# Row maxima of cross-attention scores from 32-row products in three row tiles

### Which function is being tuned?

```python
x = x + _L0_attn_ref(_layernorm(x), Wq, Wk, Wv, Wo)
x = x + _L0_xattn_ref(_layernorm(x), ctx, ...)
x = x + _L0_ffn_ref(_layernorm(x), Wr, Wg, Wu, Wd)
...
# cross-attention, 16 heads of 16
q = rms_norm(linear(x, q_w, q_b), norm_q_w)
k = rms_norm(linear(ctx_txt, k_w, k_b), norm_k_w)
v = linear(ctx_txt, v_w, v_b)
# k_img, v_img in the same way from the image rows
scores = einsum('bqhd,bkhd->bhqk', q, k) / sqrt(16)
out = einsum('bhqk,bkhd->bqhd', softmax(scores), v)   # text + image
return linear(out_txt + out_img, o_w, o_b)
```

### What does the change do?

The products for the maxima use only the queries' first part, against the keys' first and second part: 32 rows in place of 112. A new tile QM holds these 32 rows three times, in row ranges 0, 32 and 64 on; the order of the parts in KS is changed so that its rows 0 to 95 hold the keys' first and second part three times. Consecutive products take row tiles 0, 32 and 64 in turn. A new step "qm" makes QM: 12 products for 4 heads, in three column tiles, and one ScalarE copy. "qx" stays for the scores, but is moved to later places. The maxima that belong to a step are all put behind its "pv" (end), where a part of them was before between "st" and "pv" (mid). Two small tiles of the router move into another tile to make room.

```diff
@@ -61,10 +61,14 @@
 XSTEP = NPH * KT_TILES
 
 
-PARTS = [(0, 0), (1, 0), (2, 0), (0, 1), (1, 1), (0, 2), (1, 2)]
-QSLOT = [(0, 3), (3, 5), (5, 7)]
+PARTS = [(0, 0), (1, 0), (0, 1), (1, 1), (0, 2), (1, 2), (2, 0)]
+QPAIR = [(0, 2), (2, 4), (4, 6)]
+QLAST = 6
 NPART = len(PARTS)
 KROWS = XD * NPART
+TILE = 2 * XD
+NTILE = 3
+MROWS = TILE * NTILE
 XROWS = KROWS + 2
 MAXN = N_TXT // 3
 MAX_CHUNKS = [(0, MAXN), (MAXN, MAXN), (2 * MAXN, MAXN), (N_TXT, N_IMG)]
@@ -194,10 +198,10 @@
         ev += context.next() + behind.get(i, [])
     while context.after:
         ev += context.next()
-    ev += [("o", 1, 0), ("o", 1, 1), ("v", NSTEP - 1), ("qx", 0, 0), ("qx", 0, 1)]
-    ev += [("o", 1, 2), ("qx", 0, 2), ("qx", 0, 3)] + some(8) + [("o", 1, 3)] + some(4) + [("x1", 1)]
-    ev += some(5) + [("xa", 1)] + some(2) + [("xT", 1)] + some(2) + [("q", 1), ("qsq", 1)]
-    ev += some(len(early)) + [("mred", 0), ("mpost", 0), ("qr", 1), ("wd", 0), ("wd", 1), ("wrd",), ("xb", 0), ("xb", 1)]
+    ev += [("o", 1, 0), ("o", 1, 1), ("v", NSTEP - 1), ("qm", 0, 0), ("qm", 0, 1)]
+    ev += [("o", 1, 2)] + some(7) + [("o", 1, 3)] + some(5) + [("x1", 1)] + some(3) + [("qx", 0, 0), ("qx", 0, 1)]
+    ev += some(3) + [("xa", 1)] + some(3) + [("xT", 1)] + some(3) + [("q", 1), ("qsq", 1)]
+    ev += some(len(early)) + [("mred", 0), ("qm", 0, 2), ("qm", 0, 3), ("mpost", 0), ("qr", 1), ("wd", 0), ("wd", 1), ("wrd",), ("xb", 0), ("xb", 1)]
 
 
     mid = {s: [] for s in range(XSTEP)}
@@ -206,12 +210,12 @@
         s0, s1 = max(0, KT_TILES * (ph - 1) - 3), KT_TILES * ph - 3
         units = maxima(ph)
         for i, e in enumerate(units):
-            at, part = divmod(i * (s1 - s0) * 3 // len(units), 3)
-            (mid if part == 0 else end)[s0 + at].append(e)
+            end[s0 + i * (s1 - s0) // len(units)].append(e)
         end[s1 - 1] += [("mred", ph)]
         end[s1] += [("mpost", ph)]
-    for at, steps in ((2, [("qx", 1, 0), ("qx", 1, 1)]), (4, [("qx", 1, 2), ("qx", 1, 3)])):
-        end[at] += steps
+    for at, e in ((1, ("qx", 0, 2)), (2, ("qx", 0, 3)), (4, ("qm", 1, 0)), (5, ("qm", 1, 1)), (6, ("qx", 1, 0)), (7, ("qx", 1, 1)),
+                  (11, ("qm", 1, 2)), (12, ("qm", 1, 3)), (14, ("qx", 1, 2)), (15, ("qx", 1, 3))):
+        mid[at].append(e)
     for ph in range(NPH - 1):
         mid[KT_TILES * (ph + 1) + 2] += [("otr", ph)]
     for at, steps in ((30, [("atr", 0)]), (32, [("oproj", 0)]), (33, [("ln3", 0)]), (35, [("cT", 0)])):
@@ -243,8 +247,8 @@
 SCHEDULE = schedule()
 
 
-MISC1 = dict.fromkeys(("ct", "kv", "kt", "xT", "q", "qx", "mx", "mpost"), (6, 7))
-MISC3 = dict.fromkeys(("mx", "mpost", "xT", "q", "qx", "otr", "atr", "oproj", "cT"), (4, 5, 7))
+MISC1 = dict.fromkeys(("ct", "kv", "kt", "xT", "q", "qm", "qx", "mx", "mpost"), (6, 7))
+MISC3 = dict.fromkeys(("mx", "mpost", "xT", "q", "qm", "qx", "otr", "atr", "oproj", "cT"), (4, 5, 7))
 BANKS = [MISC1 | dict.fromkeys(("xt", "ak", "aq", "vt", "v"), (4, 5)) | {"s": (0, 1), "t": (2, 3)},
          MISC1 | {"v": (4,), "o": (5,), "s": (0, 1), "t": (2, 3), "mx": (0, 1, 2, 3)},
          MISC3 | {"st": (0, 2), "gu": (0, 2), "router": (7,), "dn": (4, 5)}]
@@ -314,6 +318,7 @@
         xn = sb("xn", [P, NT, D])
         qraw = sb("qraw", [P, NT, D])
         qres = xn
+        QM = sb("QM", [MROWS, 2, 2, 4, P], BF16)
         qparts = sb("qparts", [P, NT, NH, NPART, XD], BF16)
         sumsq_q = sb("sumsq_q", [P, NT])
         q_rstd = sb("q_rstd", [P, NT])
@@ -385,8 +390,7 @@
             w3p = [sb(f"w3p{k}", [P, 2, 3, FT, F], F32R, stack=sc) for k in range(W_OWN)] + w3p
             logit = sb("logit", [P, NT, E], stack=sc)
             prob = sb("prob", [P, NT, E], stack=sc)
-            beats = sb("beats", [P, NT, E, E], stack=sc)
-            ties = sb("ties", [P, NT, E, E], stack=sc)
+            beats, ties = (junk[:, i * NT * E * E:(i + 1) * NT * E * E].rearrange("p (t i j) -> p t i j", t=NT, i=E) for i in range(2))
             rank = sb("rank", [P, NT, E], stack=sc)
             gate = sb("gate", [P, NT, E], stack=sc)
             top = sb("top", [P, NT], stack=sc)
@@ -693,6 +697,15 @@
                         mm = pe.matmul(dst[0:KROWS, h * P:(h + 1) * P], qparts[:, u, 4 * g + h, :, :].rearrange("p i d -> p (i d)"),
                                        identb[:, :], start=True, stop=True)
                     mm.then_inc(done, 1)
+                elif kind_ == "qm":
+
+                    u, g = arg
+                    pe.wait_ge(q_parts, 3 * u + 1)
+                    for h in range(4):
+                        for r in range(NTILE):
+                            mm = pe.matmul(dst[TILE * r:TILE * (r + 1), h * P:(h + 1) * P], qparts[:, u, 4 * g + h, 0:2, :].rearrange("p i d -> p (i d)"),
+                                           identb[:, :], start=True, stop=True, skip_group_check=True, tile_position=(0, TILE * r))
+                    mm.then_inc(done, 1)
                 elif kind_ == "mx":
 
                     ph, h, c = arg
@@ -700,10 +713,11 @@
                     g = 2 * half + h // 4
                     if (h % 4, c) == (0, 0):
                         pe.wait_ge(ks_loaded[g], 16 * NPART)
-                        wait_read(pe, "qx", qt, g)
+                        wait_read(pe, "qm", qt, g)
                     k0, kn = MAX_CHUNKS[c]
-                    pe.matmul(dst[:, 0:kn], QS[0:KROWS, g, h % 4, qt * P:(qt + 1) * P], KS[half][0:KROWS, h // 4, h % 4, k0:k0 + kn],
-                              start=True, stop=True).then_inc(done, 1)
+                    r = TILE * ((NCHK * h + c) % NTILE)
+                    pe.matmul(dst[:, 0:kn], QM[r:r + TILE, ph % 2, h // 4, h % 4, :], KS[half][r:r + TILE, h // 4, h % 4, k0:k0 + kn],
+                              start=True, stop=True, tile_position=(r, 0)).then_inc(done, 1)
                 elif kind_ == "mpost":
                     pe.wait_ge(mneg_ready, arg[0] + 1)
                     pe.transpose(dst[0:2 * HH, 0:P], mneg[:, :], ident[:, :]).then_inc(done, 1)
@@ -879,10 +893,14 @@
                 elif kind_ == "qr":
 
                     u = arg[0]
-                    for i, (s0, s1) in enumerate(QSLOT):
+                    for i, (src_, dst_) in enumerate(((0, QLAST), (2, 3), (4, 5))):
                         act.wait_ge(q_parts, 3 * u + i + 1)
-                        act.activation(qparts[:, u, :, s0 + 1:s1, :],
-                                       qparts[:, u, :, s0:s0 + 1, :].to_broadcast([P, NH, s1 - s0 - 1, XD]), ACT.Copy).then_inc(q_copied, 1)
+                        act.activation(qparts[:, u, :, dst_, :], qparts[:, u, :, src_, :], ACT.Copy).then_inc(q_copied, 1)
+                elif kind_ == "qm":
+                    u, g = arg
+                    wait_full(act, *e)
+                    act.activation(QM[:, g // 2, g % 2, :, :], src[0:MROWS, :].rearrange("p (h n) -> p h n", h=4),
+                                   ACT.Copy).then_inc(done, 1)
                 elif kind_ == "qx":
                     u, g = arg
                     wait_full(act, *e)
@@ -1072,12 +1090,12 @@
                     if u == 0:
                         dve.wait_ge(kind_rows, 32)
                     dve.wait_ge(q_root, u + 1)
-                    part = [qparts[:, u, :, s0, :] for s0, _ in QSLOT]
+                    part = [qparts[:, u, :, s0, :] for s0, _ in QPAIR]
                     raw = qraw[:, u, :].rearrange("p (h d) -> p h d", d=XD)
                     res = qres[:, u, :].rearrange("p (h d) -> p h d", d=XD)
                     link(dve.scalar_tensor_tensor(out=qraw[:, u, :], in0=qraw[:, u, :], scalar=q_rstd[:, u:u + 1], in1=norm_q[:, :],
                                                   op0=ALU.mult, op1=ALU.mult))
-                    dve.tensor_copy(part[0], raw).then_inc(q_parts, 1)
+                    dve.tensor_copy(qparts[:, u, :, 0:2, :], raw.unsqueeze(2).to_broadcast([P, NH, 2, XD])).then_inc(q_parts, 1)
                     dve.wait_ge(q_parts, 3 * u + 1)
                     link(dve.tensor_tensor(res, raw, part[0], ALU.subtract))
                     dve.tensor_copy(part[1], res).then_inc(q_parts, 1)
```

### Where does the old version spend its time?

The page is one execution under the profiler, slowest core; times in us unless marked ns, Lnnn a source line. Parts: engine busy times, 40 slices in busy tenths (PEclk is TensorE's granted clock), DMA queues, the critical chain, the costliest instruction groups (busy, mean ns, idle before and its releaser), DMA issues.

```text
span 286.4 us, 5632 instructions; the slowest of 8 cores (282.1 to 286.4 us)
## 1 busy us (share of the span) xinstructions
PE 232.6 (81%) x2252; PEld 169.9 (59%) x2252; DVE 154.9 (54%) x368; ACT 134.7 (47%) x266; POOL 65.4 (23%) x89
## 2 busy tenths in 40 slices
PE   1399999996889669762789999999799942999992
PEld 0166665675768457320455566666467621999992
DVE  4132247528862651888559879878811026175543
ACT  0222233376962143640486586585568852342320
POOL 5000230141320220131088342000049064000000
PEclk9999999999999999995599999999989965699999
DMA  6999960000005999999534130160003300000001
GB/s 152 213 277 278 324 144 1 1 0 2 0 2 102 121 120 120 121 126 110 127 104 112 41 74 2 41 184 0 3 4 111 114 0 0 2 0 2 0 2 37
DMA packets 18776, 22.73 MB, mean 79 GB/s; under 512 B 2395, under 2 KB 15388, under 8 KB 18750
## 3 DMA queue, kind: packets, MB, share of 16 engines
q1 hardware_dynamic: 18750, 22.37, 38.6%
HBM read 16.24 MB, written 0.26 MB: 58 GB/s over the span
## 4 chain that ended last, share of the span: by engine, by line
PE 64%; DVE 20%; issue 5%; DMA 4%; ACT 3%; POOL 1%; SPq 1%; DVEq 0%; ACTq 0%
PE psum L555 13%; PE psum L741 9%; PE psum L662 8%; PE psum L723 7%; PE psum L560 6%; PE psum L705 6%; PE psum L642 5%; DVE xmax L1091 4%; DVE copied L1095 4%; DMA ks_made<-in_L_xattn_v_b 3%; PE psum L632 2%; DVE PA L1008 2%; DVE ks_wq L1053 1%; PE psum L622 1%; DVE OT L1014 1%
## 5 line engine op out<-in xcount | busy, mean ns | idle before, releaser
L903 ACT ACTIVATE PX<-psum 128x1024 f32<-128x1024 f32 (+1 forms) x52 | 53.2, 1023 | 26.6 <-PE psum L723 26.0
L1091 DVE TENSOR_REDUCE xmax<-psum 128x1 f32<-128x448 f32 (+1 forms) x104 | 53.3, 556 | 16.4 <-PE psum L705 15.8
L741 PE MATMUL psum<-PX,Vc 128*17 128x128 f32 (+1 forms) x896 | 35.8, 283 | 1.0 <-ACT PX L903 0.6
L1246 POOL TENSOR_TENSOR w3p<-w,w3p 128x512 fp32r<-128x512 f32 x24 | 29.9, 1272 | 10.0 <-ACT w3p L921 9.5
L662 PE MATMUL psum<-ks_made 128*128 128x512 f32 (+2 forms) x56 | 26.5, 632 | 5.3 <-DMA ks_made<-in_L_xattn_v_b 4.8
L555 PE MATMUL psum<-XT,w3p 128*128 128x256 f32 x192 | 26.7, 300 | 1.0 <-issue 1.0
L741 PEld LDWEIGHTS psum<-PX,Vc 128*17 128x17 f32 (+1 forms) x896 | 20.6, 99 | 10.8 <-issue 6.8
L555 PEld LDWEIGHTS psum<-XT,w3p 128*128 128x128 f32 x192 | 25.8, 208 | 1.3 <-issue 1.3
L1241 POOL CAST w3p<-w 128x1536 fp32r<-128x1536 f32 x6 | 8.8, 1472 | 60.7 <-PE psum L723 38.0
L705 PE MATMUL psum<-ks_wq,QS 112*128 112x448 bf16 x64 | 19.8, 355 | 2.9 <-DVE xmax L1091 2.9
L705 PE MATMUL psum<-ks_made,QS 112*128 112x448 bf16 x64 | 18.7, 346 | 2.9 <-DVE xmax L1091 1.8
(11 more groups left out here) (153 smaller groups left out, 359.2 us busy)
## 6 DMA issues: line engine op xcount, KB each, us to landing
ks_made<-kp SPq DMA_DIRECT2D x14, 200.1 KB, 9.9
ks_wq<-kp SPq DMA_DIRECT2D x14, 200.1 KB, 22.0
ks_wq<-in_L_attn_Wq SPq DMA_DIRECT2D x4, 512.0 KB, 10.6
wo<-in_L_attn_Wo SPq DMA_DIRECT2D x1, 2048.0 KB, 13.3
w<-in_L_ffn_Wg SPq DMA_DIRECT2D x8, 256.0 KB, 3.2
w<-in_L_ffn_Wu SPq DMA_DIRECT2D x8, 256.0 KB, 3.9
w<-in_L_ffn_Wd SPq DMA_DIRECT2D x8, 256.0 KB, 5.0
ctxk<-in_ctx SPq DMA_DIRECT2D x1, 768.0 KB, 14.1
```

Of the source, the lines that this page charges most:

```text
L741: mm = pe.matmul(OBv[32 * r:32 * r + VW, v // (MIX + 1), gg * P:(gg + 1) * P], Vc[0:kn, v, HH * half + h, :], PX[0:kn, s % XP_RING, gg, r ...
L903: act.activation(PX[0:kn, s % XP_RING, :, :], psum[0:kn, b:b + 2, :], ACT.Exp, scale=float(XD) ** -0.5).then_inc(done, 1)
L1091: dve.tensor_reduce(xmax[:, ph, h, c:c + 1], src[:, 0:MAX_CHUNKS[c][1]], X_AXIS, ALU.max).then_inc(done, 1)
L1246: ins = pool.tensor_tensor(w3p[ex][:, 1, j, :, :], w3[:, ex % W_RAW, j, :, :], w3p[ex][:, 0, j, :, :].bitcast(F32), ALU.subtract)
```

### How long did it take before?

| | before |
|---|---|
| time, median of 3 runs | 289.5 us (289.15 to 316.8) |
| the profiled execution: its time | 288.25 us |
| its span, slowest core | 286.4 us (cores 282.1 to 286.4) |
| PE busy | 232.6 us, 81% |
| DVE busy | 154.9 us, 54% |
| ACT busy | 134.7 us, 47% |
| POOL busy | 65.4 us, 23% |
| mean granted clock of the cores | 0.939 to 0.958 |

### Did it help?

The kernel now needs 4.4% more time.

The change made the kernel slower: 302.89 us against 289.5 us before, a ratio of 1.044 with a 95% interval of 1.038 to 1.050. The profiled execution took 300.98 us, and its cores span 290.1 to 298.9 us (282.1 to 286.4 before). Some executions, of this kernel and of the others, had the cores of a die at a lower clock and took longer (315.21 and 317.12 us here): the medians in this text include them, the ratios leave them out.

What follows compares the result with a forecast made beforehand. The prediction took TensorE as the bound where cross-attention steps and row maxima share the engines (busy 29.15 of 30 us). Its terms: 289.5 - 11 + 1 + 2 = 281.5 us, between 276 and 288.5.

Steps and rivals of the forecast that it cites:

- A step loses 0.3 us, and 36 steps 11 us.: Cross-attention steps with row maxima: three maxima products side by side take about 0.2 us, not 0.5, saving 11 us.
- I count 2 us: Cross-attention steps with maxima: with only three banks, a group of three products waits for the previous group's last reduction; adds 2 us.
- The new query products and their copies return about 1 us.: Cross-attention steps with row maxima: the added query products and their copies give back about 1 us of the gain.
- Phase 0 should keep its time within 1 us: Maxima ahead of the steps: bound by VectorE's reductions, so their time should change by no more than 1 us.
- And the experts theirs.: The experts' part of the kernel: it should keep its time within 1 us.
- The strongest way to the other side: Cross-attention steps: row tiles do not overlap or TensorE waits for banks every step; no 11 us gain, 1 us added, 290.5 us.

### Why was the prediction wrong?

The prediction was 281.5 us, from 289.5, and the kernel took 302.89 us (ratio 1.044).

**The main cause** is the row-tiled products between the steps of cross-attention (a step makes the scores of one tile of keys, and up to step 36 of 52 it also carries products for row maxima). They brought almost no time, and they held TensorE's clock at 1.2 GHz for longer: with one 96-row product in place of each row-tiled one, and all else as in the changed kernel, the ratio to the kernel before fell from 1.044 to 1.024 (1.013 to 1.036). That is 1.9 of the 4.4%, the largest single part.

The clock shows it most in the first ten steps, which took 26.7 us against 21.0 before. From the first maximum to step 10 it was low for 31.7 us, against 12.7 us before. With the 96-row products between the steps alone, the ten steps took 22.9 us with 4.2 us of low clock, and the ratio was 1.020 (1.005 to 1.035). The cores of the changed kernel differ in the same way, with the same instructions: core 7 got its full clock back at 146 us, needed 24.0 us for the ten steps and spans 293.7 us; core 0 got it back at 167 us, needed 29.2 us and spans 298.9 us. An estimate from these two: 21.0 us more of low clock (27.8 against 6.8) cost 5.2 us, so the 12.6 us by which the median core's low time in these steps grew are worth about 3 of the 5.7 us; grouping alone took 1.3 us there. The page "TensorE: Matmul & The Clock Gate" of the Trainium skill, Part 1, says that the throttled clock is the default and that activity of the array releases it. The traces agree where the clock falls: in the kernel before, core 6 was busy for only 4.50 of 13.00 us from 125 to 138 us, at a mean clock of 0.64. In the steps PE's busy share would have misled: it was 15.29 of 16 us in the slow case, core 6 from 142 to 158 us at clock 0.52, and 13.60 of 16 us at full clock with the 96-row products.

**"A step loses 0.3 us, and 36 steps 11 us."** This is the step that failed: a gain seen in one step, with three products and at full clock, was put down for all 36. It took the full clock for granted, which failed as told above, and three more things were wrong with it.

First, the number of products. A step in which nothing waits and which has three of them takes 1.41 us after the change, against 1.61 before. But 14 of the last 26 of the 36 steps have two, and with two such a step took 1.42 to 1.50 us already. At full clock (core 7) a group of three 96-row products, one after another, holds TensorE for 0.50 to 0.58 us and a group of two for 0.31 to 0.40; in row tiles either takes 0.29 to 0.30 where nothing waits. So three products gain 0.2 to 0.3 us and two at most 0.1.

Second, the weight loads of the score products no longer overlap with the products for the maxima. Before (core 6) and after (core 7), with the idle time before each load in square brackets:

```profile
176.26 0.11 PEld L705 LDWEIGHTS psum<-ks_made,QS 112*128 112x128 bf16 x2 [0.21 <-issue]
176.38 0.63 PEld L723 LDWEIGHTS psum<-QS,ks_wq 114*128 114x128 bf16 x8
```

```profile
178.53 0.09 PEld L719 LDWEIGHTS psum<-ks_made,QM 32*128 32x128 bf16 x2 [0.21 <-issue]
178.81 0.45 PEld L737 LDWEIGHTS psum<-QS,ks_wq 114*128 114x128 bf16 x8 [0.20 <-issue]
```

The gap between value products and maxima products was there before; the one between maxima and score products is new. It is idle time of the load path, while the maxima products still run (to 178.89), and not of PE. At the low clock the two gaps are 0.41 and 0.38 us (core 0, before 143.10 and 143.84 us). "TensorEngine Tiling (Array Packing)" of the Trainium skill, Key Properties, says that changing the tiling mode drains TensorE; the trace agrees at this change, where the next weights are loaded only when the maxima products are nearly through. From score to value products, which is a change of tiling too, no such gap shows at full clock.

Third, and this took most of what was left: three products side by side need three free banks at the same moment, and the three banks are shared with the query steps and the transposes. In the 26 steps from step 10 on, core 7 has 12 groups of three. In 5 of them all three start within 0.01 us. In the other 7 one product or two start 0.20 to 0.46 us after the first, and the group holds TensorE for 0.49 to 0.74 us, about as long as one after another. Such a group, in which two products waited until ScalarE had read a query step's bank, and the same group with 96 rows (core 7 in both):

```profile
175.27 0.80 PE L719 MATMUL psum<-ks_made,QM 32*128 32x448 bf16 x3
...
175.71 0.09 PEld L719 LDWEIGHTS psum<-ks_made,QM 32*128 32x128 bf16 x2 [0.35 <-ACT QS L907]
...
176.01 0.62 PE L737 MATMUL psum<-QS,ks_wq 114*128 114x128 bf16 x8
```

```profile
172.84 0.94 PE L721 MATMUL psum<-ks_made,QM 96*128 96x448 bf16 x3
...
173.62 0.61 PE L742 MATMUL psum<-QS,ks_wq 114*128 114x128 bf16 x8
```

The group holds TensorE for 0.74 us with row tiles and for 0.78 without. Added up over these steps, the groups of three hold it for 6.8 us against 7.7, and those of two for 6.1 against 6.3. Of this 1.1 us only 0.2 arrived: where the clock was full all through, the 26 steps took 50.8 us with row tiles and 51.0 us with 96-row products (47.9 before, on core 7). No run gave the products more banks, so what they would bring with free banks is not shown. "TensorEngine Tiling (Array Packing)" of the Trainium skill, Performance Considerations, says that tiling speeds up TensorE but not the evacuation of PSUM. The trace agrees: VectorE works for 39.8 us in these steps, against 40.0 without tiles, and the waits for a bank take the gain.

**"I count 2 us" for a group that waits for the reductions of the group before.** The mechanism was right, the size small. Grouping alone, in the kernel before, cost 1.1% (0.7 to 1.5), 3.1 us, and TensorE's idle time behind VectorE in the steps with maxima rose from 3.9 to 6.1 us (core 7).

**"The new query products and their copies return about 1 us."** Mis-sized as well: with them and with 96-row products at the old places, so without tiles or groups, the kernel was 0.8% (0.5 to 1.2) slower, 2.4 us. This includes the height of 96 in place of 112 rows and the other small edits, which no run took apart.

**"Phase 0 should keep its time within 1 us."** Phase 0 is the stretch of maxima ahead of the steps. Right in the time, 23.8 us against 23.5: VectorE is busy there for 13.12 of 15 us (115 to 130 us; 13.38 before). Its clock was low for 15.1 us in place of 8.7, which cost little there; with 96-row products everywhere the stretch took 22.6 us. With the tiles taken out of phase 0 alone its low time fell to 10.3 us and the ratio was still 1.040 (1.030 to 1.049).

**"And the experts theirs."** Nearly: the rest from step 51 on took 58.6 us against 58.0, and steps 36 to 51, which carry no maxima, 20.5 against 19.1, both with more low clock (17.6 us against 15.1, and 3.4 against 0.0). No run took this apart.

**The strongest way to the other side** was put at 290.5 us: tiles that do not overlap, or a wait for banks at every step, and no gain. Its result, no gain, is what the steps showed, by waits in some of the groups. It had no clock in it and the small sizes of grouping and query work, so it stopped 12 us short.

The three parts add up roughly: 1.9% for row tiles (1.044 less 1.024, their share of the clock included), 1.1% for grouping and 0.8% for the query steps are 3.8 of 4.4%; the rest lies within the intervals, and those of 1.044 and 1.024 do not touch. Of the 21 us between 281.5 us and the time, 11 are the gain that did not come and some 5.5 are what the row tiles cost.

What stays open is which property of the row tiles kept the clock low: the form of the products themselves, 32 rows each, or the changes of tiling that they add. The runs change both at once. With row tiles at two places of a step, as the maxima lay before, there are more changes, and the clock stayed low until 174 to 180 us on all eight cores; that fits either. Why it came back to stay at 143 to 146 us on two cores of the changed kernel and fell again on four is open as well.

### What carries over to other kernels?

Making TensorE's products smaller in a stretch whose clock has just fallen can cost more than it saves: read where the granted clock is low before the change, and ask what would raise it again, for every term of the sum that counts on full clock can grow by two thirds (eight score products 0.62 us at full clock, 1.03 at the low one). Do not carry the gain of one step over to all: count how many have three products and how many two, for a group in row tiles holds TensorE for 0.29 to 0.30 us either way. Products side by side want their banks free at the same moment: in 7 of 12 groups of three they were not, and the gain was gone. When a full PE row and fewer matmuls per microsecond come together, look at the clock row first.

### What did the runs show of the hardware?

TensorE stayed at the 1.2 GHz level while its row in the profile was full: 16.00 of 16 us busy at clock 0.50 with row tiles at the old places, and all through the first ten steps (31.6 us, TensorE busy for 30.9 of them) on all 8 cores. In the kernel with 96-row products between the steps it was busy 13.60 of 16 us in the same window, at full clock. So in these runs PE's busy share does not tell which level was granted. Row tiles themselves worked as hoped where the banks were free: two or three products of 448 columns hold TensorE for the same 0.29 to 0.30 us, where two of 96 rows hold it for 0.40 and three for 0.58.

A weight load for untiled score products did not begin behind row-tiled products until these were nearly through (0.20 us of idle load path at full clock, 22 times on core 7, and 0.38 at the low one), where behind untiled products it began at once (176.38 us, 0.12 us after theirs).
